# Clips folded into the quantisers' scale and bias, integers read directly, and an earlier gate-product barrier in a fused attention and feed-forward kernel

**Profile.** One profiled execution on the slowest core, in us unless ns is written; L12 is line 12 of the kernel. 1 busy time (PEld: TensorE's weight loads), 2 busy tenths in 40 slices (PEclk: granted clock), 3 DMA queues, 4 the chain that ended last, 5 costly groups with the idle time before them and its releaser, 6 DMA issues. The chain is left out here.

```text
span 855.7 us, 12659 instructions
## 1 busy us (share of the span) xinstructions
PE 786.4 (92%) x4747; PEld 467.2 (55%) x4747; DVE 630.4 (74%) x1148; ACT 456.0 (53%) x968; POOL 248.8 (29%) x380
## 2 busy tenths in 40 slices
PE   8998999999999999999999999998799999701998
PEld 3455466666666666666666666664344444300443
DVE  5874467888777778767878778997485589999741
ACT  5253456655656555656655555554340079695730
POOL 0210313356334455443366334343100012112000
PEclk9999999999999999999999999999899999955999
DMA  9121155757446665465575458787270000000010
GB/s 317 64 75 50 42 131 119 170 133 160 99 111 148 160 139 142 91 150 134 140 169 124 95 128 162 143 171 142 51 135 0 1 1 1 0 1 0 25 38 37
DMA packets 203437, 85.50 MB, mean 100 GB/s; under 512 B 170352, under 2 KB 186736, under 8 KB 203376
## 3 DMA queue, kind: packets, MB, share of 16 engines
q1 hardware_dynamic: 203376, 84.69, 43.3%
HBM read 31.72 MB, written 10.75 MB: 50 GB/s over the span
## 5 line engine op out<-in xcount | busy, mean ns | idle before, releaser
L318 PE MATMUL bank<-arena 128*128 128x256 f16 (+1 forms) x1872 | 261.0, 292 | 3.7 <-DVE arena L742 2.1
L318 PEld LDWEIGHTS bank<-arena 128*128 128x128 f16 x1872 | 182.8, 98 | 85.5 <-DVE arena L742 3.7
L1127 POOL TENSOR_SCALAR arena<-arena,rsum 128x256 f32<-128x256 f32 x256 | 132.7, 518 | 312.0 <-DVE rsum L808 297.9
L742 DVE SCALAR_TENSOR_TENSOR arena<-bank,arena 128x512 f16<-128x512 f32 x168 | 114.7, 689 | 117.7 <-ACT arena L552 117.3
L552 ACT ACTIVATE arena<-bank 128x512 f16<-128x512 f32 x168 | 98.8, 598 | 172.6 <-PE bank L418 95.6
L742 DVE SCALAR_TENSOR_TENSOR arena<-arena 128x512 f16<-128x512 f32 (+4 forms) x196 | 171.4, 886 | 15.8 <-ACT arena L552 15.6
L552 ACT ACTIVATE arena<-arena 128x512 f16<-128x512 f32 (+5 forms) x172 | 135.5, 809 | 61.2 <-POOL arena L1127 19.1
L594 ACT ACTIVATE arena<-bank,nmax 128x256 f32<-128x256 f32 x256 | 117.6, 471 | 60.3 <-DVE nmax L800 60.1
L432 PE MATMUL bank<-arena 128*128 128x512 f16 x512 | 122.7, 383 | 1.5 <-ACT arena L552 1.5
L494 PE MATMUL bank<-arena 128*128 128x512 f16 x528 | 114.1, 379 | 0.0
L408 PE MATMUL bank<-arena 128*128 128x256 f16 x768 | 94.3, 273 | 2.8 <-DVE arena L742 2.8
(11 more groups left out here) (99 smaller groups left out, 579.6 us busy)
## 6 DMA issues: line engine op xcount, KB each, us to landing
arena<-in_w_units SPq DMA_DIRECT2D x33, 256.0 KB, 3.6
w_ready<-arena SPq DMA_DIRECT2D x33, 256.0 KB, 3.2
arena<-in_wq SPq DMA_DIRECT2D x32, 256.0 KB, 3.5
arena<-in_wo SPq DMA_DIRECT2D x32, 256.0 KB, 3.6
arena<-in_x SPq DMA_DIRECT2D x1, 2048.0 KB, 15.0
out<-arena SPq DMA_DIRECT2D x8, 256.0 KB, 2.0
arena<-in_wk SPq DMA_DIRECT2D x4, 256.0 KB, 4.8
arena<-in_ctx_t SPq DMA_DIRECT2D x4, 256.0 KB, 5.4
```

The costliest lines, as they stand in the source:

```text
L318: last = nc.tensor.matmul(bank, a(i, c), b(j, c), start=start and c == 0 and n == 0, stop=stop and c == chunks - 1 and n == 2)
L742: return nc.vector.scalar_tensor_tensor(out=dst, in0=src, scalar=scale, in1=part, op0=ALU.mult, op1=ALU.subtract)
L1127: done = nc.gpsimd.tensor_scalar(p_s[:, t % 2, :, hh, :], p_s[:, t % 2, :, hh, :], rsum[:, t % 2, hh:hh + 1], P_SCALE, ALU.mult, ALU.mult)
```

**Old kernel.**

| what | time |
|---|---|
| median of 3 runs | 855.86 us (855.8 to 856.62) |
| the profiled execution's span | 855.7 us |
| busy: TensorE matmul, VectorE, ScalarE, GpSimd | 786.4, 630.4, 456.0, 248.8 us |
| x quantiser: extremes on all partitions (start of L981) to first rounding (L669) | 624.43 to 625.44 us |
| first rounding of x to first gate matmul (L494) | 625.44 to 628.41 us |
| gate and up matmuls (L494) | from 628.41 us, 114.12 us without a stretch of waiting |
| down matmuls (L544) | from 795.50 us, 56.99 us |
| last residual add (L1112) | 852.52 us, 0.75 us |

**Task.**

```python
def block_qdq_weight(w):                       # 4 bits, blocks of 32
    ...
def act_qdq(x, bits=ABITS):                    # ABITS = 16
    qmax = 2 ** bits - 1
    mn = jnp.minimum(jnp.min(x), 0.0)
    mx = jnp.maximum(jnp.max(x), 0.0)
    scale = jnp.maximum((mx - mn) / qmax, 1e-12)
    zp = jnp.clip(jnp.round(-mn / scale), 0, qmax)
    q = jnp.clip(jnp.round(x / scale) + zp, 0, qmax)
    return _ste(x, (q - zp) * scale)

def _L0_ffn_ref(x, w_gate, w_up, w_down):
    wg, wu, wd = (block_qdq_weight(w) for w in (w_gate, w_up, w_down))
    xq = act_qdq(x)
    up = act_qdq(jnp.einsum('bsh,ih->bsi', xq, wu))
    gate = act_qdq(jnp.einsum('bsh,ih->bsi', xq, wg))
    sig = fixed_qdq(jax.nn.sigmoid(gate), 1.0 / 65536.0)   # the same with a given scale and zp = 0
    gate = act_qdq(gate * sig)
    o = act_qdq(gate * up)
    return jnp.einsum('bsi,hi->bsh', o, wd)

x = x + _L0_xattn_ref(_layernorm(x), ctx_4096, Wq, Wk, Wv, Wo)   # 32 heads of 128, 4 KV heads
x = x + _L0_ffn_ref(_layernorm(x), w_gate, w_up, w_down)
```

**Modification.** Before, a rounded integer was clipped between two bounds by an instruction of its own. Now the rounding activation has a bias beside its scale, computed with the scale, in place of the clip; the sigmoid's input is dequantised and bounded above by one VectorE instruction, and the products read int32 tiles directly. The chain that computes a quantiser's constants has other steps: the bias must be there before the first rounding. The gate product's extremes get a reduction of their own as soon as its last tile is there, while up tiles are still computed, and 8 of its 11 tiles (P_FIRST) are rounded before up's constants exist. The up tiles rotate through all eight PSUM banks. A one-column sigmoid is issued behind the last piece of x. In the diff below, longer runs of lines that are taken out are left out, since they stand in the code above. The 16 matmuls of keep_warm(16) ahead of the down matmuls are kept, on the same event.

```diff
-P_ACT = range(5, 10)
+CAP = QMAX + 0.5 - 2.0 ** -6
+SIG_TOP = 11.090339630053647
+P_FIRST = 8
...
+        def UP_BANK(n):
+            return (4 + n) % 8
...
             pe.wait_ge(wu_loaded, 16 * FT)
-            for t in range(4):
-                pe.wait_ge(g_free, 2 * FT + min(t, 2) + 1)
+            for n in range(2 * FT):
+                if n == 4:
+                    pe.wait_ge(g_free, 2 * FT + 3)
+                if n >= 8:
+                    pe.wait_ge(u_free, n - 7)
                 for c in range(HC):
-                    mm = ffn_part(1, 0, t, c)
+                    mm = ffn_part(1, n // FT, n % FT, c, UP_BANK(n))
                 mm.then_inc(u_mm, 1)
-            ffn_tiles(1, 0, 4, u_mm, u_free)
-            ffn_tiles(1, 1, 0, u_mm, u_free)
-            pe.wait_ge(worst_out, 4)
+            pe.wait_ge(u_free, 2 * FT)
+            pe.wait_ge(worst_out, 5)
             keep_warm(16)
...
             def rounded(dst, src, q):
-                return nc.scalar.activation(dst, src, ACT.Copy, scale=qc[:, q, 6:7])
+                return nc.scalar.activation(dst, src, ACT.Identity, scale=qc[:, q, 6:7], bias=qc[:, q, 7:8])
             def xq_half(i):
-                act.wait_ge(xq_clip, i + 1)
-                hi(xq[:, 0, i % HC, (i // HC) * 512:(i // HC) * 512 + 512], x2t[:, i % HC, (i // HC) * 512:(i // HC) * 512 + 512],
+                act.wait_ge(xq_round, i + 1)
+                hi(xq[:, 0, i % HC, (i // HC) * 512:(i // HC) * 512 + 512], x2t_i[:, i % HC, (i // HC) * 512:(i // HC) * 512 + 512],
                    0.5).then_inc(xq_hi, 1)
...
+            nc.scalar.activation(spare[:, :], ident[:, 0:1], ACT.Sigmoid)
...
+            def gate_round(t):
+                rounded(gate_i[:, t, :], gate[:, t, :], QG).then_inc(g_round, 1)
...
-            rounded(top_i[:, 0:1], worst_all[:, 0, 0:1], QG).then_inc(top_round, 1)
-            for t in range(FT + 1):
-                if t < FT:
-                    rounded(gate_i[:, t, :], gate[:, t, :], QG).then_inc(g_round, 1)
+            rounded(top_i[:, 0:1], worst_all[:, 0:1], QG).then_inc(top_round, 1)
+            gate_round(0)
+            gate_round(1)
+            for t in range(FT):
+                if t + 2 < FT:
+                    gate_round(t + 2)
                 if t == 0:
-                    act.wait_ge(top_clip, 1)
-                    nc.scalar.activation(top[:, 1:2], top[:, 0:1], ACT.Sigmoid, scale=qc[:, QG, 3:4]).then_inc(top_step, 1)
+                    act.wait_ge(top_arg, 1)
+                    nc.scalar.activation(top[:, 2:3], top[:, 1:2], ACT.Sigmoid).then_inc(top_step, 1)
                     act.wait_ge(top_step, 1)
...
+                    nc.scalar.activation(top_i[:, 3:4], top[:, 2:3], ACT.Copy, scale=SIG_STEPS).then_inc(top_step, 1)
+                act.wait_ge(g_arg, t + 1)
+                nc.scalar.activation(sig[:, t % 4, :], sig[:, t % 4, :], ACT.Sigmoid).then_inc(sig_out, 1)
+                act.wait_ge(sig_out, t + 1)
+                nc.scalar.activation(sig_i[:, t % 4, :], sig[:, t % 4, :], ACT.Copy, scale=SIG_STEPS).then_inc(sig_round, 1)
+            def p_rounded(t):
+                rounded(gate_i[:, t, :], gate[:, t, :], QP).then_inc(p_round, 1)
             act.wait_ge(q_inv, 3)
+            for t in range(P_FIRST):
+                p_rounded(t)
+            act.wait_ge(q_inv, 4)
             for t in range(FT):
                 rounded(up_i[:, t, :], up[:, t, :], QU).then_inc(u_round, 1)
...
+                if t + P_FIRST < FT:
+                    p_rounded(t + P_FIRST)
             def oq_half(i):
                 b, first, end = OQ_PIECES[i]
-                act.wait_ge(oq_clip, i + 1)
-                hi(oq[:, 0, first:end, b * P:(b + 1) * P], up[:, first:end, b * P:(b + 1) * P], 0.5).then_inc(oq_hi, 1)
-
-            act.wait_ge(q_inv, 4)
+                act.wait_ge(oq_round, i + 1)
+                hi(oq[:, 0, first:end, b * P:(b + 1) * P], up_i[:, first:end, b * P:(b + 1) * P], 0.5).then_inc(oq_hi, 1)
...
+            def worst_of(q, n):
+                if q == QX:
+                    nc.vector.tensor_reduce(worst[:, 0:1], stats[:, q, 0, 0:n + 1], AX.X, ALU.max)
+                    red = nc.vector.tensor_reduce(worst[:, 1:2], stats[:, q, 1, 0:n + 1], AX.X, ALU.min, negate=True)
+                elif q == QP:
+                    nc.vector.tensor_scalar(worst[:, 0:1], stats[:, q, 0, 0:1], 0.0, None, ALU.max)
+                    red = nc.vector.tensor_reduce(worst[:, 1:2], stats[:, q, 1, 0:n + 1], AX.X, ALU.max)
+                else:
+                    red = nc.vector.tensor_reduce(worst[:, :], stats[:, q, :, 0:n + 1], AX.X, ALU.max)
                 red.then_inc(worst_out, 1)
...
+            def quantiser(q, floor, sign=1.0):
+                c, above, below = qc[:, q, :], worst_all[:, 0:1], worst_all[:, 1:2]
+                chain(nc.vector.tensor_scalar(c[:, 2:3], above, below, floor, ALU.add, ALU.max))
+                chain(nc.vector.reciprocal(c[:, 4:5], c[:, 2:3]))
+                nc.vector.tensor_scalar(c[:, 6:7], c[:, 4:5], sign * QMAX, None, ALU.mult)
+                chain(nc.vector.tensor_scalar(c[:, 8:9], c[:, 4:5], -QMAX, None, ALU.mult))
+                nc.vector.tensor_scalar(c[:, 11:12], above, c[:, 8:9], None, ALU.mult)
+                chain(nc.vector.tensor_scalar(c[:, 5:6], below, c[:, 8:9], ROUND1, ALU.mult, ALU.subtract))
+                chain(nc.vector.tensor_scalar(c[:, 0:1], c[:, 5:6], ROUND1, c[:, 11:12], ALU.add, ALU.add))
+                nc.vector.tensor_scalar(c[:, 7:8], c[:, 0:1], -CAP, CAP, ALU.min, ALU.add).then_inc(q_inv, 1)
+            def scale_of(q, worth):
+                chain(nc.vector.tensor_scalar(qc[:, q, 3:4], qc[:, q, 2:3], worth, 1.0 / QMAX, ALU.mult, ALU.mult))
+            def floor_of(q, worth):
+                chain(nc.vector.reciprocal(qc[:, q, 0:1], worth))
+                chain(nc.vector.tensor_scalar(qc[:, q, 1:2], qc[:, q, 0:1], QMAX * 1e-12, None, ALU.mult))
             dve.wait_ge(x2_stat, B)
...
+            worst_of(QX, B)
+            dve.wait_ge(x_turned, 1)
+            nc.vector.tensor_reduce(x_worst[0:2, 0:1], banks[SC][0:2, 0:P], AX.X, ALU.max).then_inc(x_top, 1)
+            dve.wait_ge(x_top, 1)
+            nc.vector.tensor_scalar(x_worst[0:2, 1:3], ident[0:2, 0:2], x_worst[0:2, 0:1], None, ALU.mult).then_inc(x_diag, 1)
+            dve.wait_ge(x_spread, 1)
+            chain(nc.vector.tensor_copy(worst_all[:, :], banks[SC + 1][:, 0:2]))
+            quantiser(QX, QMAX * 1e-12)
+            scale_of(QX, 1.0)
+            chain(nc.vector.tensor_scalar(qc[:, QX, 9:10], qc[:, QX, 3:4], 2.0 / W_SCALE, None, ALU.mult))
+            for i in range(2 * HC):
+                c, cols = i % HC, slice((i // HC) * 512, (i // HC) * 512 + 512)
+                dve.wait_ge(xq_hi, i + 1)
+                lo(xq[:, 1, c, cols], x2t_i[:, c, cols], xq[:, 0, c, cols], 0.5).then_inc(xq_lo, 1)
+            floor_of(QG, qc[:, QX, 9:10])
+            def evacuate(dst, q, n, bank, mm_sem, free_sem):
                 th, t = n // FT, n % FT
                 dve.wait_ge(mm_sem, n + 1)
-                nc.vector.tensor_scalar(dst[:, t, th * 512:(th + 1) * 512], banks[t % 4][:, :], 1.0, None,
+                nc.vector.tensor_scalar(dst[:, t, th * 512:(th + 1) * 512], banks[bank][:, :], 1.0, None,
                                         ALU.mult, ALU.max, accum_out=stats[:, q, 0, n:n + 1])
-                nc.vector.tensor_reduce(stats[:, q, 1, n:n + 1], banks[t % 4][:, :], AX.X, ALU.min, negate=True).then_inc(free_sem, 1)
+                nc.vector.tensor_reduce(stats[:, q, 1, n:n + 1], banks[bank][:, :], AX.X, ALU.min, negate=True).then_inc(free_sem, 1)
             for n in range(2 * FT):
-                evacuate(gate, QG, n, g_mm, g_free)
-            dve.sem_inc(u_free, 3)
+                evacuate(gate, QG, n, n % FT % 4, g_mm, g_free)
             dve.wait_ge(g_free, 2 * FT + 3)
-            quantisers(2, [(QG, 2 * FT, qc[:, QX, 9:10])])
+            worst_of(QG, 2 * FT)
+            dve.wait_ge(worst_red, 1)
+            quantiser(QG, qc[:, QG, 1:2])
+            scale_of(QG, qc[:, QX, 9:10])
             dve.wait_ge(top_round, 1)
-            clip(top[:, 0:1], top_i[:, 0:1], QG).then_inc(top_clip, 1)
-            def gate_clip(t):
+            nc.vector.tensor_scalar(top[:, 1:2], top_i[:, 0:1], qc[:, QG, 3:4], SIG_TOP, ALU.mult, ALU.min).then_inc(top_arg, 1)
+            def sigmoid_input(t):
                 dve.wait_ge(g_round, t + 1)
-                clip(gate[:, t, :], gate_i[:, t, :], QG).then_inc(g_clip, 1)
+                if t >= 4:
+                    dve.wait_ge(gs_out, t - 3)
+                nc.vector.tensor_scalar(sig[:, t % 4, :], gate_i[:, t, :], qc[:, QG, 3:4], SIG_TOP, ALU.mult, ALU.min).then_inc(g_arg, 1)
             def gate_product(t):
-                dve.wait_ge(sig_clip, t + 1) if t < FT - 1 else dve.wait_ge(sig_end, 1)
```

(114 more changed lines are left out.)

137 lines of the change are left out of this document (19 added, 118 removed).

**Estimate beforehand.** TensorE sets the pace through gate and up; behind up VectorE works without a gap while TensorE idles. 855.9 - 15.1 (that stretch) + 0.3 (x's quantiser) = 841.1 us; predicted 841.3 us, range 839.5 to 844.0 us.

**Effect.** The kernel now needs 1.7% less time.

The changed kernel takes 840.78 us (median of 4 runs, 840.5 to 842.71) against 855.97 us of the kernel before (855.8 to 856.62): a ratio of 0.9831 with a 95% interval of 0.9819 to 0.9843, 15.2 us less. The profiled executions have spans of 855.7 and 838.7 us, 17.0 us apart. A timing is 1.8 us longer than the span of the same execution in every run of the changed kernel. By that, an estimate, the profiled execution of the kernel before would be timed at 857.5 us, 1.5 us above the median, and that of the changed kernel at 840.5 us.

What follows compares the result with a forecast made beforehand.

Steps and rivals of the forecast that it cites:

- The forecast of the stretch: From the reduction of up's extremes to that of the product's: 29.5 us, 15.1 us less than the 44.6 us before.
- 25.0 us of products and minima: In that stretch on VectorE: 13.3 us of products and 13.3 us of minima, less the overlap of neighbours.
- 3.5 us of reduction, constants and first rounding: Ahead of the first product: partition reduction 0.8 us, constants' chain with bias 1.6 us, one rounding 1.1 us.
- 1.0 us of waiting for the second up tile: In that stretch, ScalarE interleaves the last three gate-product roundings, so the second up tile comes about 1.0 us late.
- The chance that a product of int32 tiles is slower: VectorE's product at half speed on integers: 22 products at 1.2 us more, about 862 us; chance of slower 0.03.
- the gate pass (rounding, sigmoid and gate product) just fits under the up matmuls: ScalarE about 3.2 us a tile, last product near 726 us; up evacuations catch up just before TensorE ends.
- 0.3 us of loss: In x's quantiser the clip was hidden behind the second rounding while the constants' chain grows: 0.3 us more.
- The chain was forecast to grow from 1.4 to 1.6 us: Chain of constants ahead of the first rounding, now including the bias: 1.6 instead of 1.4 us, an estimate.
- The 6.46 us of warming ahead of down: Behind the product the warming matmuls remain the longer path, so the last quantiser's lost clips give nothing.
- The forecast of 841.3 us: Whole kernel: predicted 841.3 us, with a range of 839.5 to 844.0 us.
- Its chance of 0.95 for a faster kernel: Whole kernel: chances 0.95 for faster, 0.02 for the same, 0.03 for slower.

**Why the prediction was right.**

The main cause of the outcome: 17 clips of VectorE are gone from the stretch between the reduction of up's extremes and that of the product's, in which TensorE stands idle and VectorE is the limit. That stretch took 44.60 us before and 29.74 us after, 14.9 us less; the timed medians differ by 15.2 us (855.97 and 840.78 us). With 17 clips put back there and everything else left as changed, it took 42.37 us and the kernel 855.10 us. So 12.6 of the 14.9 us are the clips' own time. The forecast didn't name the 2.2 us left: it added up the stretch after the change from its parts, and so had them in its sum. They go with four of the old clips, which took 1.5 to 1.6 us instead of 0.8 us, each begun while GpSimd worked on a gate-product tile; the change took this work of GpSimd out too. That GpSimd is the cause is not shown by a run of its own.

- The forecast of the stretch was 29.5 us: 25.0 us of products and minima, 3.5 us of reduction, constants and first rounding, and 1.0 us of waiting for the second up tile. It measured 29.74 us, and the wait for the second tile 0.93 us. With all gate-product tiles rounded ahead this wait was gone, and the stretch took 28.73 us.
- The chance that a product of int32 tiles is slower was given as the way to a slower kernel (862 us). It did not come: 1215 ns for a product of 1024 columns against 1212 ns from fp32 tiles.
- The forecast said that the gate pass (rounding, sigmoid and gate product) just fits under the up matmuls, with its last product near 726 us. It ended at 725.28 us, and VectorE waited for TensorE again, 1.02 and 1.29 us, at the last two up tiles. That the two times agree so well is luck: counted from the moment x's extremes were there, the forecast meant 101.8 us and the profile shows 104.1 us, 2.3 us more, which an execution ahead by 3.0 us hides. Repeated, with the clock's fall ahead of the gate matmuls, it was 102.6 us. Eleven more clips in that pass, 8.0 us of VectorE's time, made the stretch up to the reduction of up's extremes 5.5 us longer, so the room was some 2.5 us. With four PSUM banks instead of eight that stretch took 3.7 us more, since TensorE then waited for banks.
- The earlier reduction of the gate product's extremes is a small part of the gain. Without it, and with all roundings of the gate product behind up, the stretch between the reductions took 31.47 us, 1.7 us more.
- For x's quantiser 0.3 us of loss was forecast; from x's extremes to the first gate matmul it measured 0.57 us (4.74 against 4.17 us). The longer chain of constants goes with it, 1.76 us to the first rounding instead of 1.20 us. The chain was forecast to grow from 1.4 to 1.6 us, which holds in the product stage (1.37 and 1.56 us), where the old chain computed the constants of two tensors at once. For x alone the old chain was shorter, and it grew by 0.56 us.
- Left out of the forecast was TensorE's clock under the gate and up matmuls. In the changed kernel the 12 warming matmuls ahead of gate can end 2.08 us before the first gate matmul, and in the first profile the granted clock then stood at 0.57 from 626 to 630 us, so that 528 matmuls took 115.82 instead of 114.12 us. When the changed kernel was repeated the clock fell under the warming matmuls, which took 4.45 us for 12, and the way from x's extremes to the reduction of up's was 1.4 us shorter (120.48 against 121.92 us). Which of the two happens differs between executions.
- The 6.46 us of warming ahead of down were taken as fixed. With the same 16 matmuls the way from the last reduction to down took 5.40 to 6.70 us in twelve profiles, by when the clock rose. They do hold the down matmuls back, which follow them without a pause. With 12 instead of 16, and with earlier pieces, the way was 4.44 us in one profile and 5.61 us in another, so what fewer of them would give stays open.
- The total was met partly by size and partly by luck, with terms that cancel: 0.6 us of loss at x and up to 1.4 us at the clock stand against up to 1.3 us of shorter warming. From x's extremes to the end the kernel before took 231.5 and 230.9 us in its two profiles and the changed one 217.5 and 215.9 us, 14.0 and 15.0 us less; the forecast was 14.8 us. The two first profiles differ by 17.0 us and not by 15.2 because x's extremes, ahead of all changed code, came at 624.24 us in one and 621.20 us in the other. The changed kernel repeated had them at 624.33 us.
- The gain is 1.7% of the kernel's time (1.6 to 1.8%), clear of the noise. The forecast of 841.3 us was a gain of 1.7% as well. Its chance of 0.95 for a faster kernel doesn't say from what size on a gain counts; counted from 2% on, neither the forecast nor the result would be one.

The Trainium skill (page "TensorE: Matmul & The Clock Gate", section "What's actually happening") says that the low clock is the default and that activity releases it, and that the number of slow matmuls varies from run to run. The trace agrees: the clock was 0.5 from 750 us to the end of the idle product stage and stayed there under the first warming matmuls, and the same instructions of the attention's tail ran at either level in different executions.

**What to carry to other kernels.**

Find the stretch in which the engine that bounds the kernel stands idle, and count the instructions of the engine that is busy there: each one removed from it shortens the kernel by its pitch (0.74 us here for a clip of 128 by 1024, measured by putting them back). Instructions added beneath a busy TensorE were free only as far as the room went, some 2.5 us here. Look at the single durations too, not only at the mean: four of the 17 old clips took twice their time. In this kernel a clip behind a rounding could go into the scale and bias of the activation that rounds. When two profiles of one kernel differ by as much as the effect, read the effect from its own stage: the product stage repeated to 0.01 us while the timings of the changed kernel lay between 840.5 and 842.71 us.

**What was not expected of the hardware.**

- The rounding with a bias (Identity) took 1227 ns for 1024 columns where the rounding without one (Copy) took 1133 ns, and 800 against 708 ns for 512 columns. The function and the bias changed together, so the runs don't tell which of them costs it. It didn't matter in the product stage, where VectorE was the limit, but it made the pieces of x come every 1.22 instead of 1.13 us.
- TensorE's clock fell to 0.5 in the attention's tail in some executions and not in others, behind much the same pauses. Behind pauses of 2.40 to 3.00 us it was low right after in five profiles, and behind pauses of 2.55 to 3.02 us it stayed at 1 at first in seven. A fall right behind the pause made the way to the next transposes 1.3 to 2.6 us longer, which is more than most of the adjustments tried.
- VectorE's clip of 128 by 1024 took 1.5 to 1.6 us instead of 0.8 us when it began while a GpSimd instruction of the same shape was running, four times in each of the two profiles of the kernel before.
- A rounding followed at once by the halving of the same tile on ScalarE made the pair 0.14 us longer (1.36 against 1.22 us) than with another tile's rounding in between.
